# Cross-attention with routed feed-forward: splitting the row maxima on GpSimd, a table of token numbers, and the read of the maxima on the sync queue

**Trace summary.** The page is one execution under the profiler, slowest core; times in us unless marked ns, Lnnn a source line. Parts: engine busy times, 40 slices in busy tenths (PEclk is TensorE's granted clock), DMA queues, the critical chain, the costliest instruction groups (busy, mean ns, idle before and its releaser), DMA issues. The chain is left out here.

```text
span 404.6 us, 10459 instructions
## 1 busy us (share of the span) xinstructions
PE 319.8 (79%) x3143; PEld 247.3 (61%) x3143; DVE 260.7 (64%) x832; ACT 216.9 (54%) x517; POOL 154.2 (38%) x184
## 2 busy tenths in 40 slices
PE   1381798795998986988989989999421999999991
PEld 0261688463655654656666666765221999999990
DVE  6247554565587587588687898965560667667671
ACT  1260434484574574584675765767101667667660
POOL 5272510020132136136145173536581154454442
PEclk9965856698898798799999999999855899999997
DMA  4798977156355365366478354010134333333310
GB/s 119 156 280 225 270 230 198 30 130 166 80 158 143 83 172 171 83 177 179 106 181 199 108 147 136 6 60 4 53 106 145 81 101 95 90 104 94 101 40 1
DMA packets 68759, 50.65 MB, mean 125 GB/s; under 512 B 8337, under 2 KB 63934, under 8 KB 68720
## 3 DMA queue, kind: packets, MB, share of 16 engines
q1 hardware_dynamic: 59984, 40.25, 38.6%
q0 software_dynamic: 2864, 6.50, 4.8%
q10 hardware_dynamic: 5872, 3.42, 2.9%
HBM read 29.62 MB, written 21.06 MB: 125 GB/s over the span
## 5 line engine op out<-in xcount | busy, mean ns | idle before, releaser
L897 DVE TENSOR_REDUCE neg_max<-s_bank 128x4 f32<-128x512 f32 x128 | 87.0, 686 | 36.2 <-PE s_bank L1129 35.2
L546 ACT ACTIVATE e_ring<-st_bank 128x512 f32<-128x512 f32 x128 | 75.3, 598 | 36.7 <-PE st_bank L1119 24.1
L1129 PE MATMUL s_bank<-k_stack,q_stack 96*128 96x128 bf16 x512 | 54.0, 234 | 16.5 <-DMA k_stack<-k_scr 13.0
L475 POOL DMA_INDIRECT out_dram<-xn,q_stack x40 | 39.5, 986 | 53.0 <-DVE xn L1009 42.0
L1119 PE MATMUL st_bank<-q_stack,k_stack 99*128 99x256 bf16 x256 | 51.5, 284 | 9.5 <-DMA q_stack<-m_scr 6.9
L1129 PEld LDWEIGHTS s_bank<-k_stack,q_stack 96*128 96x128 bf16 x512 | 42.0, 106 | 24.6 <-DMA k_stack<-k_scr 10.5
L1098 PE MATMUL pv_bank<-e_ring,v_blk 128*32 128x128 f32 x1024 | 56.1, 292 | 0.0
L433 POOL TENSOR_TENSOR q_parts<-q_rest,q_parts 128x512 bf16<-128x512 f32 x8 | 9.2, 1156 | 96.4 <-ACT q_parts L557 96.4
L1275 PE MATMUL pv_bank<-w_stage 128*128 128x128 f32 x320 | 42.8, 277 | 0.7 <-DVE w_stage L984 0.7
L1275 PEld LDWEIGHTS pv_bank<-w_stage 128*128 128x128 f32 x320 | 38.9, 192 | 1.5 <-DVE w_stage L984 1.3
L632 ACT ACTIVATE w_rawT<-w1T 128x512 f32 x40 | 25.2, 630 | 27.0 <-issue 20.8
(11 more groups left out here) (176 smaller groups left out, 601.4 us busy)
## 6 DMA issues: line engine op xcount, KB each, us to landing
q_stack<-q_scr SPq DMA_DIRECT2D x32, 192.0 KB
k_stack<-k_scr SPq DMA_DIRECT2D x16, 384.0 KB
q_stack<-routed SPq DMA_DIRECT2D x40, 130.0 KB, 2.1
q_scr<-q_parts SPq DMA_DIRECT2D x8, 384.0 KB, 8.2
k_scr<-k_parts SPq DMA_DIRECT2D x8, 384.0 KB, 6.0
ctx_in<-in_ctx_dram SPq DMA_DIRECT2D x8, 256.0 KB, 3.0
ctx_first<-in_ctx_dram SPq DMA_DIRECT2D x8, 256.0 KB, 8.7
w_stage<-in_L_ffn_W_dram SPq DMA_DIRECT2D x8, 256.0 KB, 5.4
```

The lines of the kernel that those rows point to most:

```text
L475: pool.indirect_dma_start(out=out_rows, out_offset=bass.IndirectOffsetOnAxis(ap=tile_in[q][:, TOKEN:TOKEN + 1].bitcast(I32), axis=0), in_= ...
L546: act.activation(e_ring[:, pos % 4], st_bank[:, pos % 2], ACT.Exp).then_inc(s["exp_done"], 1)
L897: dve.tensor_reduce(neg_max[:, (pos // 4) % 2, SG * (pos % 4):SG * (pos % 4 + 1)], s_bank[:, pos % 2], AX.X, ALU.max, negate=True).then_in ...
L1129: last = pe.matmul(s_bank[:, pos % 2, j, :], q_stack[(r + 1) % 2][0:SROWS, pr, j % 2, S * b:S * (b + 1)], k_stack[(r + 1) % 2][0:SROWS, pr ...
```

**Timings so far.**

| | before |
|---|---|
| median of 3 runs | 412.56 us (407.2 to 416.37) |
| profiled execution, its own time / span | 406.45 us / 404.6 us |
| mean granted TensorE clock | 0.87 of full speed |
| busy: TensorE matmuls / weight loads | 319.8 us (79%) / 247.3 us (61%) |
| busy: VectorE / ScalarE / GpSimd | 260.7 us (64%) / 216.9 us (54%) / 154.2 us (38%) |
| DMA | 50.65 MB, mean 125 GB/s |

**Task.**

```python
x = x + xattn(layernorm(x), ctx, ctx, Wq, Wk, Wv, Wo, lens)    # 32 sequences x 128 tokens x 128
x = x + ffn(layernorm(x), centroids, gamma, beta, W1, b1, W2, b2)

# xattn: 16 heads of 8; scores over 128 keys, masked behind valid_lens
scores = einsum('bhqd,bhkd->bhqk', q, k) / sqrt(8)
attn = softmax(where(mask, -1e9, scores))
out = einsum('bhqk,bhkd->bhqd', attn, v) @ Wo.T

# ffn: each token goes to one of 8 experts (128 -> 512 -> 128)
expert = argmax(feats @ centroids.T)
alpha = sigmoid(sum(feats * centroids[expert]))
y = feats_n + relu(feats_n' @ W1[e].T + b1[e]) @ W2[e].T + b2[e]     # the expert's own layer norm, gamma, beta
out = alpha * y + (1 - alpha) * feats
```

**Change tried.** The four operations that split the maxima go from VectorE's stream to GpSimd's: the first half of a chunk behind the copy of the kept columns, the second half at the end of the step, behind the scatters. `neg_max` gets a second buffer, so that VectorE waits for the split of the half before and not of the one just ended. The token numbers come from a table made once by an iota on GpSimd, from which GpSimd copies four columns per chunk, in place of a counter that VectorE casts and advances. The read of the rows of maxima back into `q_stack` is issued by the sync queue and no longer by ScalarE's: for the second half behind the context load, for the first half behind the writes of the split queries and keys and ahead of the wait for them and of the stack load.

```diff
--- before.py
+++ after.py
@@ -103,7 +103,7 @@
         o_norm = sb("o_norm", [P, H, DH])
         oT_norm = sb("oT_norm", [P, S])
         z_inv = sb("z_inv", [P, H, 1])
-        neg_max = sb("neg_max", [P, 2, H])
+        neg_max = sb("neg_max", [P, 4, H])
         m_parts = sb("m_parts", [P, 3, H, 2], BF16)
         m_rest = sb("m_rest", [P, H, 2])
         mT = sb("mT", [96, S], BF16)
@@ -160,7 +160,7 @@
         before = sb("before", [P, E], BF16)
         place_f = sb("place_f", [P, CB, E])
         place = [sb(f"place{i}", [P, CB], I32) for i in range(2)]
-        token_f = sb("token_f", [P, CB])
+        tokens = sb("tokens", [P, B], I32)
         expert_id = sb("expert_id", [P, E])
         expert_base = sb("expert_base", [P, E])
         upto = sb("upto", [P, P], BF16)
@@ -210,7 +210,7 @@
                  "wo_done x1_done out_done0 out_done1 out_done2 out_done3 stack_init0 stack_init1 ones_init v_init pool_turn sp_turn "
                  "vec_in b2_in w_in0 w_in1 w_in2 w_in3 w1t_done w2t_done w1raw_ready w2T_ready beta_done w1T_ready b1_ready "
                  "route_init stat_step stats_ready route_vars pl_step feats_ready z_ready residual_ready best_ready choice_step here_ready before_ready rank_read fT_done fT_ready score_done "
-                 "gate_exp place_step place_ready onehot_ready rank_done row_ready score_read vec_turn token_next scattered vec_turned vecT_ready "
+                 "gate_exp place_step place_ready onehot_ready rank_done score_read vec_turn scattered vec_turned vecT_ready "
                  "count_done table_step pad_ready padded0 padded1 table_ready tile_in0 tile_in1 tile_in2 tile_in3 tile_in4 tile_in5 tile_in6 tile_in7 "
                  "zt_done zT_ready up_done0 up_done1 w1_here w2_here hidT_ready0 hidT_ready1 down_done ysum_ready y_ready").split()
         s = {n: sem(n) for n in names}
@@ -264,6 +264,12 @@
                     sp.dma_start(q_stack[r][HROWS * i:HROWS * (i + 1), :, i, columns], q_rows[i][:, :, columns]).then_inc(s["stack_in"], 16)
                 sp.dma_start(k_stack[r][0:SROWS, :, columns], k_scr.rearrange("(s i) c t -> (i c) s t", i=16)[:, :, columns]).then_inc(s["stack_in"], 16)
 
+            def max_rows(c, half, buf):
+
+                sp.wait_ge(s["m_written"], 16 * (2 * c + half + 1))
+                sp.dma_start(q_stack[buf][SROWS:MROWS, :, :, 2 * S * half:2 * S * (half + 1)].rearrange("p s i t -> p (s i) t"),
+                             m_scr.rearrange("(p h b) t -> p h (b t)", p=3, b=2)).then_inc(s["m_in"], 16)
+
             def step(t, r):
 
                 k = 2 * t + r
@@ -279,6 +285,8 @@
                     sp.wait_ge(s["cT_done"], k + 1)
                     sp.sem_inc(s["sp_turn"])
                     load_ctx(k + 1)
+                if not known or 2 <= k < NCH + 2:
+                    max_rows(k - 2, 1, r)
                 if not known or k < NCH:
                     if not (known and k == 0):
                         sp.wait_ge(s["stack_in"], 96 * k)
@@ -294,6 +302,9 @@
                         if hi - lo > end - first:
                             part = part.broadcast_to([P, hi - lo, TOK])
                         sp.dma_start(scr[:, lo:hi, :], part).then_inc(s["scr_written"], 16)
+                if not known or 1 <= k <= NCH:
+                    max_rows(k - 1, 0, (r + 1) % 2)
+                if not known or k < NCH:
                     sp.wait_ge(s["scr_written"], 96 * (k + 1))
                     if not known or k >= 2:
                         sp.wait_ge(s["st_done"], SLOTS * (k - 2) + SLOTS // 2)
@@ -315,6 +326,7 @@
             step(NCH // 2 - 1, 0)
             step(NCH // 2 - 1, 1)
             step(NCH // 2, 0)
+            step(NCH // 2, 1)
 
 
             pad(sp, 0)
@@ -386,8 +398,7 @@
                 pool.iota(expert_base[:, :], pattern=[[ROOM, E]], base=0, channel_multiplier=0, allow_small_or_imprecise_dtypes=True)
                 pool.iota(tile_bound[:, :], pattern=[[P, T // P]], base=0, channel_multiplier=0, allow_small_or_imprecise_dtypes=True)
                 pool.iota(tile_id[:, :], pattern=[[1, NTILE]], base=0, channel_multiplier=0, allow_small_or_imprecise_dtypes=True)
-                pool.iota(token_f[:, :], pattern=[[S, CB]], base=0, channel_multiplier=1,
-                          allow_small_or_imprecise_dtypes=True).then_inc(s["route_init"], 1)
+                pool.iota(tokens[:, :], pattern=[[S, B]], base=0, channel_multiplier=1).then_inc(s["route_init"], 1)
                 pool.wait_ge(s["route_init"], 3)
 
                 pool.dma_start(routed[E * ROOM:E * ROOM + P, :], empty[:, :]).then_inc(s["scattered"], 16)
@@ -409,6 +420,8 @@
                 if not (isinstance(c, int) and c == 0):
                     pool.wait_ge(s["scattered"], 16 + 16 * CB * (c - 1))
                 pool.wait_ge(s["feats_ready"], c + 1)
+                pool.sem_inc(s["pool_turn"])
+                pool.tensor_copy(rows[buf][:, :, TOKEN].bitcast(I32), tokens[:, bass.ds(CB * c, CB)])
                 pool.tensor_tensor(rows[buf][:, :, D:2 * D], feats[:, :, :], x_all[:, bass.ds(CB * c, CB), :], ALU.add).then_inc(s["residual_ready"], 1)
 
             def normalise_again(c, buf):
@@ -432,6 +445,23 @@
                 pool.wait_ge(s[ready], k + 1)
                 pool.tensor_tensor(parts[:, 2, :], rest[:, :], parts[:, 1, :], ALU.subtract).then_inc(s[lo], 1)
 
+            def max_parts(c, half):
+
+                nm = neg_max[:, 2 * half:2 * half + 2, :].rearrange("q b h -> q h b")
+                n = 2 * c + half + 1
+                pool.wait_ge(s["max_done"], CREDIT + SLOTS * c + 8 * half + 8)
+                if not (isinstance(c, int) and c == 0 and half == 0):
+                    pool.wait_ge(s["mt_done"], 2 * c + half)
+                pool.sem_inc(s["pool_turn"])
+                pool.tensor_copy(m_parts[:, 0], nm).then_inc(s["m_hi"], 1)
+                pool.wait_ge(s["m_hi"], n)
+                pool.tensor_tensor(m_rest[:, :, :], nm, m_parts[:, 0], ALU.subtract).then_inc(s["m_rest1"], 1)
+                pool.wait_ge(s["m_rest1"], n)
+                pool.sem_inc(s["pool_turn"])
+                pool.tensor_copy(m_parts[:, 1], m_rest[:, :, :]).then_inc(s["m_mid"], 1)
+                pool.wait_ge(s["m_mid"], n)
+                pool.tensor_tensor(m_parts[:, 2], m_rest[:, :, :], m_parts[:, 1], ALU.subtract).then_inc(s["mp_ready"], 1)
+
             def keep_columns(c, buf):
                 if isinstance(c, int) and c == 0:
                     pool.wait_ge(s["v_init"], 2)
@@ -448,6 +478,7 @@
                     low_part(k, q_parts, q_rest, "q_mid", "q_lo")
                 if not known or 1 <= k <= NCH:
                     keep_columns(k - 1, (r + 1) % 2)
+                    max_parts(k - 1, 0)
                 if not known or k < NCH:
                     low_part(k, k_parts, k_rest, "k_mid", "k_lo")
                 if not known or 3 <= k < NCH + 3:
@@ -456,6 +487,8 @@
                     normalise_again(k - 3, (r + 1) % 2)
                 if not known or 4 <= k < NCH + 4:
                     scatter(k - 4, r)
+                if not known or 1 <= k <= NCH:
+                    max_parts(k - 1, 1)
 
             step(0, 0)
             constants()
@@ -523,12 +556,6 @@
                 act.activation(mT[:, :], mT_ps, ACT.Copy).then_inc(s["mT_ready"], 1)
                 act.wait_ge(s["mT_ready"], 2 * c + half + 1)
                 act.dma_start(m_scr, mT[:, :]).then_inc(s["m_written"], 16)
-
-            def max_rows(c, half, buf):
-
-                act.wait_ge(s["m_written"], 16 * (2 * c + half + 1))
-                act.dma_start(q_stack[buf][SROWS:MROWS, :, :, 2 * S * half:2 * S * (half + 1)].rearrange("p s i t -> p (s i) t"),
-                              m_scr.rearrange("(p h b) t -> p h (b t)", p=3, b=2)).then_inc(s["m_in"], 16)
 
             def step(t, r):
                 k = 2 * t + r
@@ -584,12 +611,8 @@
                         normed_out(k - 3, 2 + pos // 4)
                     if sc and pos == 10:
                         max_out(k - 1, 0)
-                    if sc and pos == 13:
-                        max_rows(k - 1, 0, (r + 1) % 2)
                     if st and pos == 2:
                         max_out(k - 2, 1)
-                    if st and pos == 4:
-                        max_rows(k - 2, 1, r)
                     if pick and pos == 3:
                         act.wait_ge(s["best_ready"], k - 3)
                         act.activation(gate_e[:, :, :], best[:, :, :], ACT.Exp, scale=-1.0).then_inc(s["gate_exp"], 1)
@@ -740,20 +763,6 @@
             mask_ctx(0)
             x_scales(0, 0, 2 * CB)
             ones_rows(1)
-
-            def max_parts(c, bp, known):
-                nm = neg_max[:, :, :].rearrange("q b h -> q h b")
-                dve.wait_ge(s["max_done"], CREDIT + SLOTS * c + 8 * bp + 8)
-                if not (known and c == 0 and bp == 0):
-                    dve.wait_ge(s["mt_done"], 2 * c + bp)
-                n = 2 * c + bp + 1
```

(19 more changed lines are left out.)

**After the run.** The kernel now needs 5.0% more time.

The changed kernel takes 430.91 us (median of 10; 427.16 to 439.63), the kernel before 414.81 us beside it (median of 10). The ratio is 1.0504, with a 95% interval of 1.044 to 1.0569: 5% slower. The time lies outside the range that was given, and on the other side.

A forecast was written before the change was run, and what follows sets the result against it. The prediction held the attention step bound mostly by TensorE, with DMA waits of 13.0 us for stacked keys and 6.9 us for maxima. It summed 412.6 - 4 - 4 + 4 to about 408 us, range 394 to 424 us.

The forecast's parts named there:

- The way to a slower kernel: Second half's read queues behind the broadcast context load, about 4 us late for slot 8 in five steps: 428 us.
- the rival: Second half's read late at slot 8 behind the broadcast load, 428 us; slower by over 2% given chance 0.28.
- The first half's read: In the sync queue ahead of the next stack load: 4 us off maxima waits, some 4 us given back.
- the waits for the maxima at the steps' start: Second score pass: a 1.24 us wait should go; of 6.9 us in all, 4 us counted as gain.
- a stack load issued 0.7 us later: Sync queue, behind the first half's read: gives back some 4 us over seven steps.
- VectorE's relief: Split of the maxima (16.5 us) and token cast (7.3 us) leave VectorE, about 24 us; gain put at 4 us.
- The split on GpSimd: Same four links on GpSimd, estimated 1.3 us; counted as nothing, though keys may be written up to 1 us later.

**Why the prediction was wrong.**

The main cause of the loss is one transfer's place in the order of issue. The read that brings the second half's row maxima back was moved behind the broadcast context load. It was then late for slot 8 of the next step's second score pass, in five steps, by 4.36, 4.96, 4.25, 4.57 and 3.58 us. With the read put ahead of the context load and nothing else changed, the kernel took 417.29 us instead of 430.91: 13.6 us back. The second cause is the first half's read: the sync queue waits in order until the maxima for it have been written, and the stack load of the next chunk stands behind it. With this read alone back in ScalarE's queue the kernel took 422.71 us, 8.2 us back; with both reads back there it took 411.12 us. So the second half's read costs 13.6 us and the first half's 8.2 us while the other stands where the change put it, 11.6 and 6.2 us while the other is out of the way, and the two make up the whole 19.8 us between the changed kernel and the one with its reads on ScalarE. The two moves alone, put into the kernel before, made 432.86 us out of 412.12 us.

Point by point:

- *The way to a slower kernel was named and given too little weight.* The prediction worked out that the second half's read would queue behind the broadcast load, which lands 8.7 us after its issue, and come about 4 us late in each of five steps, for 428 us. These waits came, 21.7 us in five steps, and the kernel took 430.91 us. But they stood as the rival, with a slower kernel at a chance of 0.28, although the rows for it (issue order from the code, 8.7 us from the page) were as firm as any that carried the sum. The step that failed is the one that counted nothing for this read in the sum. That the rival's 428 us came so near is partly luck: it added 20 us for this read alone, while taking its lateness away gave back 13.6 us, as the waits for the keys then grew from 17.9 to 23.7 us. The rest of the loss is the first half's read, which the rival did not contain.
- *Its mechanism was only half right.* The prediction spoke of queueing in the sync queue. With the read in ScalarE's own queue and its issue ending 0.04 to 0.06 us behind the broadcast load's, slot 8 still waited 4.19, 4.08, 4.25 and 3.37 us; in the one step of that run where it ended 0.05 us ahead, slot 8 did not wait. What counted in these runs was whether the read's issue ended some hundredths of a microsecond ahead of the load's, not which queue it stood in. The Trainium skill says, in "DMA: Bandwidth & Descriptors", section "Issuing engines are not separate DMA queues", that transfers from the scalar, sync and GpSimd engines run on the same 16 DMA engines and interleave whichever engine started them; the trace agrees that another queue is no way past (3.37 to 4.25 us of waits), but a 24 KB read that held up its reader until 7 us after its issue had ended (202.00 to 208.99 us) shows little interleaving with the load. What held it there is not shown.
- *The first half's read: nothing was forecast in all and a loss came.* The prediction took 4 us off for the waits for the maxima at the steps' start and put 4 us back for a stack load issued 0.7 us later. The first part held: outside slot 8 these waits fell from 6.9 to 1.3 us. The second was sized too low: with the second half's read out of the way, the waits for the keys were 23.7 us, 10.7 us more than in the kernel before. It overlooked that the sync queue would stop until the maxima had been written. In the changed kernel's trace the write is issued at 197.07 us, the read at 198.51 us and the stack load at 199.34 us. With the first half's read alone back in ScalarE's queue the stack load was issued 2.4 us ahead of that write (196.26 against 198.65 us), and the kernel took 422.71 us, 8.2 us less than the changed one.
- *VectorE's relief: right work, too high a price.* The rows that left VectorE add up to 24.4 us (17.9 us for the split, 6.5 us for the cast and advance of the token numbers), as the forecast of about 24 us had it, though its 0.91 us for a cast was the longest of eight (0.50 us on average) and it left the advance out; the page's busy time fell by 18.9 us. The prediction gave this 4 us; with the reads on ScalarE the kernel was 1.0 us faster than before (ratio 0.9949, 0.9889 to 1.001), which is no difference that can be told. TensorE had hardly waited for VectorE: of its idle time before the score matmuls in the kernel before, 13.0 us of 16.5 ended with the keys.
- *The split on GpSimd: rightly counted as nothing.* It mostly takes 1.25 us there instead of 0.84 us on VectorE, and the transposes come later still; with the split on GpSimd and both reads on ScalarE the kernel was as fast as before (411.12 against 412.12 us).
- *The waits and the time.* A wait at slot 8 leaves something behind: TensorE stood nearly still for 4.6 us and then worked for 6.8 us at a granted clock of 0.50 to 0.56 (nearly its lower level, 1.2 GHz); its matmuls' busy time rose from 319.8 to 325.0 us for the same 3143 instructions. Even so the waits at slot 8 cost less than their length: 21.7 us of them went, and 13.6 us came back, because the next steps then waited longer for the keys. With 15.9 us of such waits and both reads in ScalarE's queue, the kernel took 414.25 us (ratio 1.018, 0.9832 to 1.0529), between 3.1 us (medians) and 6.8 us (traces) more than with the read at its old place.

What stays open: why the read, a small transfer in a queue of its own, comes only after the broadcast load; and how much exactly each wait costs. The kernel with only the second half's read on the sync queue (422.71 us) and the one with that read late on ScalarE (414.25 us) differ by 8.5 us in the medians and by 6.4 us in the second score pass of their traces (222.3 and 215.9 us), with 5.5 us more waits for the maxima (26.7 and 21.2 us); with so wide an interval on the second of them, what is left over cannot be told from noise.

**What to carry to other kernels.**

Before moving a small transfer into another queue, look up what is issued just ahead of it there and how long that takes to land: here a 24 KB read was waited for 8.2 us after its issue, about as long as the 256 KB load in front of it took (8.3 us). A queue that is issued in order and waits for a late result delays everything listed behind that wait (8.2 us of the kernel here), so put such waits behind the transfers that the next step starts with. Taking 18.9 us of busy time off an engine for which little waited gained nothing that could be told; the idle time before the bounding engine, and its releasers, bounds in advance what can be gained.

**What the runs showed of the hardware that was not expected.**

- A 256 KB load that repeats one row of 512 bytes per sequence in all 128 partitions takes 8.3 us from issue to landing (8.7 us in the kernel before); a plain 256 KB load just ahead of it takes 3.1 us, and a plain one in its place 4.3 us. With the plain one in its place, at the cost of no longer replacing masked keys, the changed kernel took 392.21 us, 4.7% less than the kernel before (ratio 0.9534, 0.9188 to 0.9879). The writes of the split queries behind it landed in 3.3 us and not 7.5 us, and over half of the gain in the trace came while the pipeline filled (6.9 of 12.0 us); what each part gives is not shown.
- Whether the small read was late or not was decided by less than a tenth of a microsecond. Its issue ended at least 0.15 us ahead of the broadcast load's in all five steps of the kernel before, with no wait at slot 8. With the read back in ScalarE's queue it once ended only 0.02 us ahead, with a wait of 2.10 us. Issued one slot later, it ended 0.05 us ahead in one step, with no wait, and 0.04 to 0.06 us behind in four, with waits of 3.37 to 4.25 us.
